# Turned normed tiles spread over three banks at the joints, and the first feed-forward unit split by batch

**Profiler page.** How to read it: one execution, slowest core, us unless ns; L and a number is a source line. 1 busy time by engine, 2 the same in 40 slices (tenths; PEclk the granted TensorE clock), 3 DMA queues, 4 the chain that set the end, 5 groups by cost and what they waited for, 6 DMA issues and landing times.

```text
span 1707.9 us, 28815 instructions
## 1 busy us (share of the span) xinstructions
PE 1664.2 (97%) x9088; PEld 1413.5 (83%) x9088; DVE 1266.8 (74%) x2349; ACT 900.2 (53%) x2448; POOL 592.0 (35%) x714
## 2 busy tenths in 40 slices
PE   8999999999999998998999999999999998899999
PEld 7888888888888887987888888888888886688887
DVE  5788888788888887534778787877787779755655
ACT  2666566656656645332544555555544455555543
POOL 4425354353536254332213131212222104354442
PEclk9999999999999999999999999999999999999999
DMA  4122222221312221001101011010101002021111
GB/s 154 38 69 68 68 76 72 74 77 58 98 39 96 74 90 63 1 1 32 38 9 54 22 39 31 31 31 31 31 31 31 25 0 87 13 83 59 56 61 50
DMA packets 47711, 87.78 MB, mean 51 GB/s; under 512 B 6576, under 2 KB 6576, under 8 KB 47536
## 3 DMA queue, kind: packets, MB, share of 16 engines
q1 hardware_dynamic: 47664, 87.19, 16.2%
HBM read 77.73 MB, written 9.44 MB: 51 GB/s over the span
## 4 chain that ended last, share of the span: by engine, by line
PE 57%; DVE 5%; ACT 2%; issue 1%; POOL 1%; DVEq 0%; ACTq 0%; POOLq 0%
PE ring L323 11%; PE ring L324 10%; PE ring L325 10%; PE scores L323 4%; PE scores L324 4%; PE scores L325 4%; PE turned L323 3%; PE turned L325 3%; PE turned L324 3%; PE scores L745 2%; PE turned L819 2%; PE turned L785 1%; PE turned L812 1%; ACT p L845 1%; DVE ot_lo L954 1%
## 5 line engine op out<-in xcount | busy, mean ns | idle before, releaser
L323 PE MATMUL ring<-xt_hi,w_lo 128*128 128x512 f32 x640 | 251.0, 392 | 3.7 <-issue 1.4
L324 PE MATMUL ring<-xt_lo,w_hi 128*128 128x512 f32 x640 | 249.7, 390 | 0.0
L325 PE MATMUL ring<-xt_hi,w_hi 128*128 128x512 f32 x640 | 249.1, 389 | 0.0
L588 POOL TENSOR_SCALAR w_hi<-w_raw 128x512 fp32r<-128x512 f32 x96 | 67.5, 703 | 490.8 <-PE turned L806 302.5
L323 PE MATMUL ring<-wd_hi,ot_lo 128*128 128x512 f32 x512 | 206.8, 404 | 13.1 <-DVE ot_lo L954 5.7
L836 ACT CAST pt_hi<-turned 128x512 fp32r<-128x512 f32 x192 | 100.7, 594 | 191.5 <-PE turned L812 186.5
L325 PE MATMUL ring<-wd_hi,ot_hi 128*128 128x512 f32 x512 | 200.8, 392 | 0.0
L324 PE MATMUL ring<-wd_lo,ot_hi 128*128 128x512 f32 x512 | 200.2, 391 | 0.0
L564 ACT ACTIVATE lv_early<-code_early 128x512 f32<-128x512 f32 x224 | 123.6, 649 | 56.2 <-POOL code_early L555 56.2
L323 PEld LDWEIGHTS ring<-xt_hi,w_lo 128*128 128x128 f32 x640 | 120.4, 188 | 28.3 <-issue 3.1
L325 PEld LDWEIGHTS ring<-xt_hi,w_hi 128*128 128x128 f32 x640 | 120.1, 188 | 25.6
(11 more groups left out here) (250 smaller groups left out, 4424.3 us busy)
## 6 DMA issues: line engine op xcount, KB each, us to landing
w_raw<-w_attn_dram SPq DMA_DIRECT2D x96, 256.0 KB, 3.0
wd_raw<-w_dense_dram SPq DMA_DIRECT2D x64, 256.0 KB, 2.6
code_early<-codes_dram SPq DMA_DIRECT2D x28, 256.0 KB, 2.7
absmax_early<-absmax_dram SPq DMA_DIRECT2D x56, 128.0 KB, 2.9
kept_dram<-deq_early SPq DMA_DIRECT2D x28, 256.0 KB, 2.0
stage<-kept_dram SPq DMA_DIRECT2D x28, 256.0 KB, 2.7
code_late<-codes_dram SPq DMA_DIRECT2D x14, 256.0 KB, 2.6
absmax_late<-absmax_dram SPq DMA_DIRECT2D x28, 128.0 KB, 2.9
```

The lines of the kernel that those rows point to most:

```text
L323: nc.tensor.matmul(o, l_lo, r_hi, start=start, stop=False)
L324: nc.tensor.matmul(o, l_hi, r_lo, start=False, stop=False)
L325: return nc.tensor.matmul(o, l_hi, r_hi, start=False, stop=stop)
```

**Old kernel.**

| what | value |
|---|---|
| time, median of 3 | 1710.33 us (1709.3 to 1710.89) |
| profiled execution | 1709.63 us, span 1707.9 us, mean granted clock 0.996 |
| TensorE matmuls / VectorE / ScalarE / GpSimd busy | 97% / 74% / 53% / 35% of the span |
| feed-forward, 1500 to 1600 us | TensorE 100.00 of 100 us busy |
| 1456 to 1462 us and 1476 to 1482 us | granted clock 0.72 in each; 1.00 in the stretches around them |
| the eight transposes of a norm_turn, at full clock | 1.03 to 1.04 us |
| first feed-forward unit on TensorE (gate and up, 512 tokens) | 1469.13 to 1474.58 us, 5.45 us |

**Computes.**

```python
x = x + attention0(layernorm(x), w_qkv, w_dense)      # 32 heads, 8 kv groups, head size 128
x = x + lora_experts(layernorm(x), A, B, Wr)          # 64 experts, top 16
x = x + attention1(layernorm(x), Wq, Wk, Wv, Wo)      # rms-normed q and k, alibi
# the last part, with 4-bit weights, hidden size 1792:
x = x + (silu(layernorm(x) @ Wg.T) * (layernorm(x) @ Wu.T)) @ Wd.T
```

**Change tried.** The first of the two tiles of four `norm_turn` steps in the attentions (batches 0 and 1 at either joint) and of the two in the feed-forward's opening (batches 2 and 3) goes into the side bank, the second into a ring bank, where both went into ring banks before. The first feed-forward unit (512 tokens) is cut by batch: its first 256 tokens, gate and up, are computed in the second attention's tail ahead of `pv`, and its last 256 in the opening. The second unit is cut by kind: gate, then the turning of batch 3, then up. For that the bank pairs of even and odd units change places.

```diff
-        s += [("mask", 0), ("pv",)] + ([("norm_turn", 0)] if b == 3 else []) + ...
+        s += [("mask", 0), ("pv",)] + ([("norm_turn", 0, True)] if b == 3 else []) + ...
@@ def tail_steps(rms):
     if rms:
-        s = [("pt_split",), ("norm_write", 1, "act"), ("pv",), ("norm_turn", 1), ("ffn", ("lines", 0, 1, 0))]
+        s = [("pt_split",), ("ffn", ("unit", 0, (0, 1), 0)), ("norm_write", 1, "act"), ("pv",), ("norm_turn", 1, True)]
+        s += [("ffn", ("lines", 0, 1, 0))]
...
-    s += [("expert", ("ranks", 0, 0)), ("pv",), ("norm_turn", 1), ("expert", ("scores", 0)), ("expert", ("split_a", 4))]
+    s += [("expert", ("ranks", 0, 0)), ("pv",), ("norm_turn", 1, True), ("expert", ("scores", 0)), ("expert", ("split_a", 4))]
@@ attention, pe_steps
+                    elif step[0] == "ffn":
+                        behind_second["pe"](pe, [step[1]], 0)
@@ nf4
-            gu = [tuple(turned[:, k, :, :].rearrange("p a b -> p (a b)") for k in range(2)),
-                  tuple(scores1[:, k:k + 2, :].rearrange("p a b -> p (a b)") for k in (0, 2))]
+            gu = [tuple(scores1[:, k:k + 2, :].rearrange("p a b -> p (a b)") for k in (0, 2)),
+                  tuple(turned[:, k, :, :].rearrange("p a b -> p (a b)") for k in range(2))]
...
-            opening = [("centre", 1, 0), ("unit", 0), ("norm_stats", [3]), ("norm_root", [3], "dve")]
-            opening += [("norm_write", 3, "dve"), ("norm_turn", 2), ("silu", 0), ("h", 0), ("h_hi", 0), ("norm_turn", 3)]
-            opening += [("h_lo", 0), ("unit", 1), ("lines", 1, 0, 0), ("silu", 1), ("h", 1), ("h_hi", 1)]
+            opening = [("centre", 1, 0), ("unit", 0, (0, 1), 1), ("norm_stats", [3]), ("norm_root", [3], "dve")]
+            opening += [("norm_write", 3, "dve"), ("norm_turn", 2, True), ("silu", 0), ("unit", 1, (0,)), ("h", 0)]
+            opening += [("h_hi", 0), ("norm_turn", 3, True), ("h_lo", 0), ("unit", 1, (1,)), ("lines", 1, 0, 0), ("silu", 1), ("h", 1), ("h_hi", 1)]
...
-                        cols = slice(half * HALF, (half + 1) * HALF)
+                        kinds = step[2] if len(step) > 2 else (0, 1)
+                        first, last = (step[3], step[3]) if len(step) > 3 else (0, 1)
+                        cols = slice(half * HALF + first * SEQ, half * HALF + (last + 1) * SEQ)
+                        into = slice(first * SEQ, (last + 1) * SEQ)
                         if isinstance(i, int) and i == 0 and mm == 0:
-                            eng.wait_ge(s_ring_free, xt_at[2 * half + 1])
+                            eng.wait_ge(s_ring_free, xt_at[2 * half + last])
                         above(eng, s_h, u - 1)
-                        for kind in range(2):
+                        for kind in kinds:
...
-                                ins = mm3(gu[k % 2][kind], wq_hi[:, w, at], wq_lo[:, w, at], xt_hi[:, c, cols],
+                                ins = mm3(gu[k % 2][kind][:, into], wq_hi[:, w, at], wq_lo[:, w, at], xt_hi[:, c, cols],
                                           xt_lo[:, c, cols], start=c == 0, stop=c == DC - 1)
-                            ins.then_inc(s_gu, 1)
+                            if last == 1:
+                                ins.then_inc(s_gu, 1)
```

More of the change, by code:

```diff
@@ L154, in last_slot_steps @@
     else:
-        s += [("mask", 0), ("pv",)] + ([("norm_turn", 0)] if b == 3 else []) + ([("ffn", ("lines", 0, 0, 0))] if rms and b == 3 else [])
+        s += [("mask", 0), ("pv",)] + ([("norm_turn", 0, True)] if b == 3 else []) + ([("ffn", ("lines", 0, 0, 0))] if rms and b == 3 else [])
         s += [("max", 0, 0), ("exp", 0), ("max", 1, 0)] + (norm_begin([b - 2], "pool") if b >= 2 else [])
@@ L1768, in nf4 @@
             behind_second["act"], behind_second["dve"], behind_second["pool"] = act_steps, dve_steps, pool_steps
+            behind_second["pe"] = pe_steps
             return pe, act, dve, pool, sp
```

**Effect.** New time over old: 0.998, so close to no change.

| | before | after |
|---|---|---|
| time, median of 9 runs | 1709.3 us | 1704.72 us |
| ratio, 95% interval | | 0.998 (0.9971 to 0.9989) |
| profiled execution | 1709.63 us, span 1707.9 us | 1707.73 us, span 1706.0 us |
| joint 1 in the profile | 37.72 us | 36.49 us |
| joint 2 in the profile | 42.89 us | 40.91 us |

The change made the kernel faster by 0.2%, 0.11 to 0.29% by the interval, which is 3.4 us of 1709.3 (1.9 to 4.9 us). The two medians by themselves lie 4.6 us apart, inside that interval. The kernel before stands here at 1709.3 us and not at 1710.33, since its nine runs are counted and not three.

A forecast was written before the change was run, and what follows sets the result against it. The prediction took the kernel as bound by TensorE (97% busy), with about 11 us winnable at the joints; 1.1 + 2.9 = 4.0 us took 1710.3 to about 1706.3 us. It predicted 1706.2 us, between 1703.8 and 1708.8 us.

The forecast's parts named there:

- First joint: First attention's end: side bank removes the scores' 1.12 us wait behind batch 1's turning, router chain moves too; about 1.1 us gained.
- Last slots: Last attention slots: a wait of up to 1.8 us goes, but TensorE then waits for probabilities on VectorE's chain; nothing gained.
- The side banks in the second joint: Second attention's tail: the 1.1 us wait before the output projection goes; no separate term in the sum.
- The half unit in the tail: Before pv: 2.7 us of work fills the 1.90 us gap; batch 2's normed tile comes perhaps 0.4 us early, near 1473.2 us.
- The wait of some 2.9 us ahead of batch 2: Opening: TensorE, through near 1470.3 us, waits some 2.9 us for batch 2's normed tile, probably with a lowered clock behind.
- Unit 1: Feed-forward opening: unit 1's gate fills the old 2.79 us wait, and the unit ends about 4 us earlier.
- Second joint: Up to the down product, which waits for the last weight split: its chain through ScalarE's lines gains about 2.9 us.
- The sum: Whole kernel: 1.1 + 2.9 = 4.0 us gained, taking 1710.3 to about 1706.3 us.
- The rival on the other side: Half unit and opening: clock falls cost about 1.4 us each, plus longer ScalarE and VectorE chains; near 1712 us; slower 5%.

**Why the prediction came out as it did.**

Two lengths in the profile are used here. The first joint goes from the transposes that open the last slot of the first attention to the turning of batch 2 among the experts: 37.72 us before, 36.49 us after. The second goes from the transposes that end the last slot of the second attention to the first down product of the feed-forward part: 42.89 us before, 40.91 us after. `pv` is the product of probabilities and values in the tail between them, and batch 2's statistics are the first step of its norm, on VectorE.

**The main cause.** The kernel became 3.4 us (0.2%) faster, and most of that comes from one part of the change: the second feed-forward unit is cut into gate and up, with the gate computed while TensorE would have stood waiting to turn batch 3. Put alone into the kernel before, this cut took 0.9982 of its time (0.9973 to 0.9991, 3.1 us less). From the start of batch 2's statistics to the first down product it was 30.8 us in all five profiled kernels that have the cut and 33.7 to 34.1 us in the three that don't. What it frees is VectorE: its product of silu and up for that unit stood 3.87 us waiting for TensorE's up before (3.96 and 4.37 us in the two changed kernels that keep the unit whole), and with the cut it waits 1.17 us for ScalarE's silu and comes 2.75 us sooner behind the statistics. The second part is the side bank at the first joint, 1.2 us: that joint is 36.5 to 36.6 us in the five profiled kernels with it and 37.7 to 37.8 us in the three without.

**First joint, forecast 1.1 us.** It measured 37.72 - 36.49 = 1.23 us. The scores behind batch 1's turning no longer wait 1.12 us for a bank, and the router and the norm behind them moved with them: batch 2's turning waits 0.51 us for its normed tile against 0.43 us before.

**Last slots, forecast nothing.** In the second attention the output projection there did start 1.05 us earlier (1446.90 us against 1447.95), and the transposes behind it started at 1454.98 us against 1454.92, with their wait for the probabilities up from 0.79 to 1.29 us and a new one of 0.43 us ahead of it. The early start on TensorE ahead of VectorE's chain was given back in full.

**The side banks in the second joint.** The prediction counted a removed wait of 1.1 us there but credited nothing to it in the sum. With side banks alone this joint took 43.11 us against 42.89 us: nothing. Two kernels whose half unit ran at full clock, one without side banks and one with them, both took 8.61 us from the start of the joint to batch 2's statistics.

**The half unit in the tail, forecast to bring batch 2's tile 0.4 us earlier.** This is the step that missed. In the profiled execution the tile came 0.94 us later (1473.78 us against 1472.84). The prediction costed the half unit at full clock, 2.7 us, of which 1.9 us would be free. The granted clock was 0.50, its lower level of 1.2 GHz, from about 1455.5 to 1458.9 us, and the half unit took from 1456.13 to 1460.30 us, 4.17 us. So `pv` began 2.39 us later than before, ran at full clock where it had run at the low one, and was still 0.97 us late at its end (the turning behind it starts at 1462.38 us against 1461.41), and with it the sum, the statistics and the root that hang on it. With the half unit taken out and all else kept, the second joint was 40.07 us against 40.91 us, so it costs 0.84 us in such an execution.

It was not so in each. Of the four profiled kernels with the half unit the clock fell in it in two, and there batch 2's tile came 0.9 us later behind the start of the joint than before; it stayed at full in the other two, where the half unit took 2.95 and 2.96 us (still over 0.2 us more than costed) and the tile came 0.6 us earlier (8.61 us from the start of the joint to the statistics, against 9.23 us before). In the four profiled kernels without the half unit `pv` ran at a lowered clock every time (3.5 to 3.7 us, against 2.1 us at full clock), so what the tail would take without it at full clock is not shown. What the half unit is worth in the mean stays open: the whole times don't resolve it, 0.9978 of the kernel before without the half unit, 0.998 with it, with intervals of about 0.1% on either side.

**The wait of some 2.9 us ahead of batch 2, with a lowered clock behind it.** Both came, 2.99 us and 0.72 in the stretch from 1476 us. That the length agrees is in part luck: TensorE was through with the tail and the other half unit near 1471.6 us, 3.0 us earlier than before, where 1470.3 us and over 4 us were forecast, and the tile it then waits for was late too. What the prediction feared of the clock was too much: with the wait filled by unused matmuls the clock stayed at 1.00 there and the joint was 40.93 us against 40.91, though the filler overran the wait by 0.89 us. The kernels whose clock stayed up there without any filler, one without the half unit and one without side banks, say the same: from batch 2's statistics to the down product they took 30.79 and 30.77 us, the changed kernel with its fall 30.78 us. The end of the joint hangs on ScalarE's lines (the 4-bit weights' decoding), VectorE and GpSimd's weight splits, and TensorE waits 1.72 us for them in place of 0.95 when it comes earlier.

**Unit 1, the second unit, ends 4 us earlier.** It ended 2.3 us earlier (the next unit starts at 1483.90 us against 1486.21), for the late tile and the low clock above.

**Second joint, forecast 2.9 us.** It was 42.89 - 40.91 = 1.98 us in the profiled pair. The forecast had 0.4 us of its 2.9 ahead of batch 2's tile, so some 2.5 us behind it. The part behind batch 2's statistics gained 33.66 - 30.78 = 2.88 us, and the part ahead of them lost 0.90 us.

**The sum.** 4.0 us were forecast and 3.4 us measured, 1.9 to 4.9 us by the interval. The two joints of the profiled pair, 1.23 + 1.98 = 3.21 us, account for it. The forecast time, 1706.2 us, was also worked out from 1710.3 us, and the kernel before took 1709.3 us in its nine runs, so part of the distance to the measured 1704.72 us lies there. The gain through the cut unit and the first joint's bank took the paths that were forecast. They came out 0.4 and 0.1 us larger than forecast and so made up in part for the 1.3 us of the half unit's miss; that is luck.

**The rival on the other side**, that the clock falls in the half unit and again in the opening and the chains get longer: the falls came, in the profiled execution, and the chain ahead of the statistics did get longer, but by 0.9 us. The second fall cost nothing that the joint's length shows, since other engines set its end. The time was therefore not on that side.

**What to carry to other kernels.**

Before work is moved into a wait, look for the chain of other engines that hangs on what stands behind the wait. The half unit went into a gap of 1.90 us and took 3.0 us at full clock and 4.2 us where the clock fell in it; the chain behind came 0.6 us earlier in the one case and 0.9 us later in the other, and TensorE's idle time moved to the next hand-over. Filler is safer where TensorE waits for the last link of the chain and another engine waits for what the filler brings forward, as with the gate ahead of batch 3's turning (2.9 us for one reordering). A freed bank is worth its wait only if what then starts early also feeds the next wait: 1.2 us at one joint, nothing at the other.

**What the runs showed of the hardware.**

The clock falls in other places from one execution to the next, also where the work is the same. The profiled execution after the change had two stretches with a mean clock of 0.91 (700 to 720 and 780 to 800 us) where the kernel before had 1.00 with TensorE equally busy (19.75 and 19.76 of 20 us in the first). Over the nine runs of the changed kernel the mean granted clock went from 0.994 to 0.998 and the time broadly with it: 1707.69 and 1707.73 us at 0.994, 1702.8 and 1703.54 us at 0.998 (and the shortest, 1702.45 us, at 0.997). That spread is more than the effect of the change, so a single pair of executions could not have shown it, while the lengths of the stretch from batch 2's statistics to the down product agreed within 0.02 us over five kernels (30.77 to 30.79 us), with the clock at 0.72 for part of it in one and at full in others.

The Trainium skill, page "TensorE: Matmul & The Clock Gate", section "What's actually happening", says that the gate's activity window "doesn't reset when your kernel starts", so that where the clock changes depends on where in it the work happens to lie. The falls told above, in other places with the same work, agree with that; that this is their cause no run here shows.

Eighteen plain float32 matmuls of the identity by itself, 128x128, stood in the trace as 36 rows and took 4.18 us at full clock, 0.23 us each, where eight transposes of the same shape took 1.04 us, 0.13 us each. As filler such a matmul is to be counted at nearly twice a transpose.
